# Start-up loads and the values' product of a pooled-attention layer with product-key memory: three issuers, four query signals, a product inside the first block

## The edit

Four things are changed. The first pair's tokens are loaded by SyncE before anything else, and not after setup. The weights, still loaded once seven tiles are zeroed, are issued by SyncE, ScalarE and GpSimd instead of by SyncE alone; the staging tiles of two of them move from the ring to slot 0 of the gathered rows, since the ring now holds the tokens. The queries are signalled after every second head (one bank), and VectorE waits bank by bank. The values' product moves out of prep into block 0, one half after each of two steps (steps 0 and 2, or 2 and 4 where a new list is made), in banks 4 and 7 in place of 0 to 3; what starts the blocks is now that the queries have been read, and the reader of the values waits at the end of the block.

```diff
+VALUES_AT, VALUES_AT_FRESH = (0, 2), (2, 4)
...
-        wpk_sb = ring[:, 0:4 * P].rearrange("p (g c) -> p g c", g=4)
-        pkb = ring[:, 4 * P:4 * P + 4 * 4 * NK].rearrange("p (g h k) -> p g h k", g=4, h=4)
+        early = g_rows[:, 0, :, :].rearrange("p x c -> p (x c)")
+        wpk_sb = early[:, 0:4 * P].rearrange("p (g c) -> p g c", g=4)
+        pkb = early[:, 4 * P:4 * P + 4 * 4 * NK].rearrange("p (g h k) -> p g h k", g=4, h=4)
...
+        wd_sp, wd_act, wd_pool = [], [(con[:, :], consts)], []
         for b, r in enumerate(both):
+            wd_sp += [(wkey2[r, r], w_key), (wqry2[r, r], w_qry), (vblk[r, b:b + 1], v_tok.unsqueeze(1)),
+                      (tokb[r, :], b_tok.unsqueeze(1)), (wkt[r, :], wkT), (bq[r, :], bqT)]
+            wd_act += [(wqh[r, :, r], wqvT[:, 0:512].rearrange("c (h w) -> c h w", h=H)),
+                       (wvf[r, :, b, :], wqvT[:, 512:1024].rearrange("c (h w) -> c h w", h=H)),
+                       (fan2[r, r], faninT), (wvb[r, :], wqvT[:, 1024:1536])]
+            wd_pool += [(wpk_sb[:, :, r], wpkT.rearrange("g p c -> p g c")),
+                        (wqd[:, :, r], wqT.rearrange("(h w) c -> w h c", h=H))]
+        wd_sp += [(pkb[32 * a:32 * a + 32, :, a, :], pkT[:, 32 * a:32 * a + 32, :].rearrange("g p k -> p g k"))
+                  for a in range(4)]
+        wd_act += [(bvf[:, :], b_qv[512:1024].partition_broadcast(P)),
+                   (bvb[:, :], b_qv[1024:1536].partition_broadcast(P)),
+                   (fb[:, :], b_fanin.partition_broadcast(P))]
+        wd_pool += [(wo2, wo.rearrange("(h w) n -> w h n", h=H))]
...
         @block.sync
+            tokens_in(0)
             sp.wait_ge(s["zeroed"], ZEROS)
-            for dst, src in wd:
+            for dst, src in wd_sp:
                 sp.dma_start(dst, src).then_inc(s["w_loaded"], 16)
-            sp.wait_ge(s["setup_done"], 1)
...
-                if now:
+                if now and near:
...
+                    tokens_in(p)
...
         @block.gpsimd
+            pool.wait_ge(s["zeroed"], ZEROS)
+            for dst, src in wd_pool:
+                pool.dma_start(dst, src).then_inc(s["w_sent"], 16)
...
         @block.scalar
+            act.wait_ge(s["zeroed"], ZEROS)
+            for dst, src in wd_act:
+                act.dma_start(dst, src).then_inc(s["w_loaded"], 16)
...
-                    act.wait_ge(s["vf_done"], p + 1)
+                    act.wait_ge(s["q_read"], p + 1)
...
         @block.tensor
-            pe.wait_ge(s["w_loaded"], 16 * len(wd))
+            pe.wait_ge(s["w_loaded"], W_LOADED)
+            pe.wait_ge(s["w_sent"], W_SENT)
...
                     ins = mm(s_of(h), wqh[:, h, :], x1t[:, 0:NW], start=True, stop=True)
-                ins.then_inc(s["q_ready"], 1)
+                    if h % 2:
+                        ins.then_inc(s["q_ready"], 1)
                 turn(unit)
-                pe.wait_ge(s["q_read"], p + 1)
-                for half in range(2):
-                    for i in range(2):
-                        ins = mm(psum[0:HT, 2 * half + i, :], x1t[:, half * HT:half * HT + HT],
-                                 wvf[:, 4 * i:4 * i + 4, :, :].rearrange("p h b w -> p (h b w)"), start=True, stop=True)
+                weigh(last)
+
+            def values(p, half):
+                for i, bank in enumerate((b4, b7)):
+                    ins = mm(bank[0:HT, :], x1t[:, half * HT:half * HT + HT],
+                             wvf[:, 4 * i:4 * i + 4, :, :].rearrange("p h b w -> p (h b w)"), start=True, stop=True)
                 ins.then_inc(s["vf_ready"], 1)
-                weigh(last)
...
                 if now:
-                    pe.wait_ge(s["vf_done"], p + 1)
+                    pe.wait_ge(s["q_read"], p + 1)
...
+                    if now and k == 0 and j in values_at:
+                        half = values_at.index(j)
+                        if half == 0:
+                            pe.wait_ge(s["tok_sub"], p + 1)
+                            if near:
+                                pe.wait_ge(s["sims_read"], q + 2 if fresh else 4 * (p - 1) + 2)
+                        else:
+                            pe.wait_ge(s["vf_done"], 2 * p + 1)
+                        values(p, half)
...
                 pe.wait_ge(s["ot_added"], n + 1)
+                pe.wait_ge(s["vf_done"], 2 * p + 2)
...
         @block.vector
-                dve.wait_ge(s["q_ready"], p + 1)
                 for h in range(H):
+                    if h % 2 == 0:
+                        dve.wait_ge(s["q_ready"], 4 * p + h // 2 + 1)
...
+            def values(p, half):
+                dve.wait_ge(s["vf_ready"], 2 * p + half + 1)
+                for i, bank in enumerate((b4, b7)):
+                    hs = slice(4 * i * C, 4 * (i + 1) * C)
+                    ins = V.tensor_tensor(
+                        vf[:, half, i * 512:(i + 1) * 512].rearrange("p (h b w) -> p h b w", h=4, b=2),
+                        bank[0:HT, :].rearrange("p (h b w) -> p h b w", h=4, b=2),
+                        bvf[0:HT, hs].rearrange("p (h w) -> p h w", h=4).unsqueeze(2).to_broadcast([HT, 4, 2, C]),
+                        ALU.add)
+                ins.then_inc(s["vf_done"], 1)
```

More of the change, by code:

```diff
@@ L143, in end @@
         assert self.n == self.per, (self.sem, self.n)
-TOK_LINKS, PREP_LINKS, BLK_LINKS, POST_LINKS, TOPK_LINKS, TILE_LINKS, SAVE_LINKS = 15, 14, 15, 10, 149, 3, 2
+TOK_LINKS, PREP_LINKS, BLK_LINKS, POST_LINKS, TOPK_LINKS, TILE_LINKS, SAVE_LINKS = 15, 11, 15, 10, 149, 3, 2
 SETUP_LINKS = 21
@@ L267, in build @@
         tri = con[0:HT, C_TRI:C_TRI + HT]
-        names = """zeroed w_loaded setup_dve setup_wc wc_ready setup_done
+        names = """zeroed w_loaded w_sent setup_dve setup_wc wc_ready setup_done
             x_loaded tok_proj tok_z tok_tanh tok_scores tok_sub tok_exp tok_var tok_sqrt tok_dve tok_done x1_done
@@ L285, in build @@
         both = [slice(0, C), slice(C, 2 * C)]
-        wd = [(con[:, :], consts)]
+        wd_sp, wd_act, wd_pool = [], [(con[:, :], consts)], []
         for b, r in enumerate(both):
[L288 to L301, removed]
+            wd_sp += [(wkey2[r, r], w_key), (wqry2[r, r], w_qry), (vblk[r, b:b + 1], v_tok.unsqueeze(1)),
[11 more added lines that the diff above has]
+        wd_pool += [(wo2, wo.rearrange("(h w) n -> w h n", h=H))]
+        W_LOADED, W_SENT = 16 * (len(wd_sp) + len(wd_act)), 16 * len(wd_pool)
         block = ctx.enter_context(nc.Block())
@@ L348, in _, with tokens_in @@
         def _(sp):
+            def tokens_in(p):
+                sp.dma_start(xt, xT[bass.ds(p, 1), :, :].rearrange("a p l -> p (a l)")).then_inc(s["x_loaded"], 16)
+                for hb in range(4):
+                    half, b = hb // 2, hb % 2
+                    src = bass.AP(x.tensor, p * (2 * L * C) + (b * L + half * HT) * C, [[C, HT], [1, WIN * C]])
+                    sp.dma_start(xw[:, hb * WIN * C:(hb + 1) * WIN * C], src).then_inc(s["x_loaded"], 16)
+            tokens_in(0)
             sp.wait_ge(s["zeroed"], ZEROS)
-            for dst, src in wd:
+            for dst, src in wd_sp:
                 sp.dma_start(dst, src).then_inc(s["w_loaded"], 16)
-            sp.wait_ge(s["setup_done"], 1)
             def iteration(p, now, near, far):
-                if now:
+                if now and near:
                     sp.wait_ge(s["tok_done"], p + 1)
@@ L625, in blk @@
                 bias = BIAS_AT if k or fresh else BIAS_AT_FIRST
+                values_at = VALUES_AT_FRESH if fresh else VALUES_AT
                 if now:
-                    pe.wait_ge(s["vf_done"], p + 1)
+                    pe.wait_ge(s["q_read"], p + 1)
                     pe.wait_ge(s["exps_done"], n + 1)
@@ L676, in blk @@
                                 pe.wait_ge(s["at_read"], 4 * n + 1)
+                                if k == 0:
+                                    pe.wait_ge(s["vf_done"], 2 * p + 2)
                             if lst and (k or now):
@@ L693, in blk, with attend @@
                 if now:
-                    attend(n, q, 4 * tile[0] + tile[1] if tile else None)
-            def attend(n, q, c):
+                    attend(p, n, q, 4 * tile[0] + tile[1] if tile else None)
+            def attend(p, n, q, c):
                 pe.wait_ge(s["v_done"], n + 1)
@@ L776, in _ @@
                 ch.link(V.memset(tile, 0.0))
-            dve.wait_ge(s["w_loaded"], 16 * len(wd))
+            dve.wait_ge(s["w_loaded"], W_LOADED)
             ch.wait()
@@ L921, in prep @@
                     pass
[L922 to L934, removed]
-                cn.end()
+                cn.end()
+            def values(p, half):
[8 more added lines that the diff above has]
+                ins.then_inc(s["vf_done"], 1)
             topc = Chain(dve, s["topk_dve"], TOPK_LINKS, s["dve_passed"])
@@ L1110, in blk @@
                             causal_pt(c, t, HEADS_AT.index(j - 3))
+                    if now and k == 0 and j - 1 in values_at:
```

(1 more changed line is left out.)

## What the kernel has to compute

```python
h = tok(x)                      # 9-token windows, softmax over the window -> 248 tokens
h = h + attn(layernorm(h))
h = h + ffn(layernorm(h))

def attn(x):                    # 8 heads of width 64
    v = x @ wqv_w.T + wqv_b     # gives q, vf, vb, each [b, t, 8, 64]
    k = x[:, :, None, :] * wk
    a = softmax(-sum(|q_s - k_t|) / 8 over s, with one zero row added)
    o = (a over s applied to vf) + (a over t applied to vb), summed over heads
    y = o * sigmoid(1.702 * o)
    return x + y @ fanin_w.T + fanin_b

def ffn(x):                     # product keys, 8 heads
    q = x @ Wq / 8
    top 16 of 64 x 64 pairs of half keys, softmax of the 16 scores
    k, v = weighted sums of 16 gathered rows of keys_table, values_table
    return causal_attention(q, k, v) @ Wo
```

## Baseline

| | |
|---|---|
| median of three runs | 5611.99 us (5609.26 to 5614.11) |
| the profiled execution's own time | 5619.32 us |
| its span in the profile | 5617.3 us |
| TensorE busy | 3716.0 us, 66% |
| VectorE busy | 3206.8 us, 57% |
| ScalarE busy | 3330.1 us, 59% |
| GpSimd busy | 3770.8 us, 67%, of which 3770.6 in the gathers of L391 |
| mean granted TensorE clock | 0.798 of full speed |
| chain that ended last, by engine | POOL 27%, PE 24%, ACT 18%, issue 16%, DVE 13% |

### Its profile

The page is one execution under the profiler, slowest core; times in us unless marked ns, Lnnn a source line. Parts: engine busy times, 40 slices in busy tenths (PEclk is TensorE's granted clock), DMA queues, the critical chain, the costliest instruction groups (busy, mean ns, idle before and its releaser), DMA issues.

```text
span 5617.3 us, 121513 instructions
## 1 busy us (share of the span) xinstructions
PE 3716.0 (66%) x49160; PEld 2424.3 (43%) x49160; DVE 3206.8 (57%) x9976; ACT 3330.1 (59%) x2902; POOL 3770.8 (67%) x3972
## 2 busy tenths in 40 slices
PE   4983777677766777677776777677767777333224
PEld 3552444444444444444444444444444444222213
DVE  4666664556657666566656666556656666334421
ACT  2652888487766777487756777487747777000000
POOL 0004776667777777777777777777777777777774
PEclk7996888788888888788878888788878888555555
DMA  1001111111121111211121111211121111111111
GB/s 27 2 11 30 54 51 45 51 44 53 55 64 52 55 53 55 62 54 54 54 63 53 54 53 55 62 54 54 54 62 53 53 54 55 53 54 53 53 53 35
DMA packets 144097, 282.13 MB, mean 50 GB/s; under 512 B 74512, under 2 KB 75664, under 8 KB 143504
## 3 DMA queue, kind: packets, MB, share of 16 engines
q0 software_dynamic: 126976, 260.30, 16.3%
q1 hardware_dynamic: 16528, 13.68, 0.8%
HBM read 272.71 MB, written 1.02 MB: 49 GB/s over the span
## 4 chain that ended last, share of the span: by engine, by line
POOL 27%; PE 24%; ACT 18%; issue 16%; DVE 13%; DMA 0%; SPq 0%; DVEq 0%; POOLq 0%; ACTq 0%; PEldq 0%
POOL g_rows L391 27%; ACT ring L440 17%; PE psum L636 12%; DVE at_eq L1001 2%; DVE at_eq L999 2%; PE psum L712 1%; PE psum L643 1%; PE psum L716 1%; PE psum L618 1%; DVE code L1003 1%; PE psum L534 1%; DVE ring L1066 1%; ACT sm L428 1%; PE psum L512 1%; DVE small L1030 1%
## 5 line engine op out<-in xcount | busy, mean ns | idle before, releaser
L391 POOL DMA_INDIRECT g_rows<-in_tables,idx x3968 | 3770.6, 950 | 1796.8 <-issue 1679.4
L440 ACT ACTIVATE ring<-qp,nx1t 128x1984 f32<-128x1984 f32 x1580 | 2932.2, 1941 | 277.5 <-DVE vf L926 170.5
L636 PE MATMUL psum<-ring,wpat 128*32 128x248 f32 x32768 | 2163.5, 425 | 839.3 <-ACT ring L440 615.4
L636 PEld LDWEIGHTS psum<-ring,wpat 128*32 128x32 f32 x32768 | 1144.3, 124 | 1755.0 <-ACT ring L440 658.7
L1066 DVE TENSOR_SCALAR ring<-qp,x1t 128x1984 f32<-128x1984 f32 x468 | 882.8, 1919 | 63.2 <-PE psum L636 53.9
L512 PE MATMUL psum<-g_rows,wz 128*32 128x128 f32 x7936 | 319.3, 304 | 588.6 <-DMA g_rows<-in_tables,idx 553.4
L428 ACT ACTIVATE sm<-psum,small 124x124 f32<-124x124 f32 (+1 forms) x256 | 103.8, 410 | 995.9 <-DVE small L1030 968.0
L831 DVE COPY acc<-psum 128x128 f32<-128x128 f32 (+1 forms) x256 | 73.5, 287 | 940.9 <-PE psum L512 931.4
L512 PEld LDWEIGHTS psum<-g_rows,wz 128*32 128x32 f32 x7936 | 261.3, 122 | 653.6 <-issue 598.4
L838 DVE COPY kvt<-psum 128x128 f32<-128x128 f32 (+1 forms) x256 | 72.5, 283 | 626.7 <-PE psum L521 610.7
L955 DVE FIND_INDEX8 ti<-tv,e_keys 124x8 uint32<-124x64 f32 (+1 forms) x1536 | 295.6, 214 | 1.3 <-issue 1.3
(11 more groups left out here) (168 smaller groups left out, 3507.5 us busy)
## 6 DMA issues: line engine op xcount, KB each, us to landing
g_rows<-in_tables,idx POOLq DMA_INDIRECT x3968
ring<-in_x SPq DMA_DIRECT2D x32, 279.0 KB
ring<-in_xT SPq DMA_DIRECT2D x8, 128.0 KB
out_h<-outb SPq DMA_DIRECT2D x32, 31.0 KB
wqh<-in_wqvT SPq DMA_DIRECT2D x2, 128.0 KB, 2.7
wvf<-in_wqvT SPq DMA_DIRECT2D x2, 128.0 KB, 2.7
wvb<-in_wqvT SPq DMA_DIRECT2D x2, 128.0 KB, 2.7
wqo<-in_wqT SPq DMA_DIRECT2D x2, 128.0 KB, 3.0
```

What stands on the lines that cost most here:

```text
L391: nc.gpsimd.indirect_dma_start(g_rows[:, u % SLOTS, i, :], None, tables, bass.IndirectOffsetOnAxis(idx[:, t, at_tok:at_tok + 1], 0))\
L440: ins = nc.scalar.activation(d[:, j % RING, g, :].rearrange("p (h a b) -> p h a b", h=H, a=QA), qp[:, :, :, :].rearrange("p a h b -> p h a ...
L636: ins = mm(s_of(h, slice(32 * g, 32 * g + 32)), wpat[:, h, 15 - j:47 - j], d[:, j % RING, g, h * NW:h * NW + NW], start=(j == 0 and h % 2 ...
```

## On the chip

Faster: a run takes 0.53% less time than it did.

| | before | with the change |
|---|---|---|
| median | 5613.05 us (5609.26 to 5616.49, 4 runs) | 5583.77 us (5581.72 to 5585.23, 4 runs) |
| ratio | | 0.9947, 95% interval 0.9932 to 0.9962 |
| the profiled execution's own time | 5619.32 us | 5581.72 us |
| its span | 5617.3 us | 5579.9 us |

The change takes 29 us off, 0.5%. The profiled execution of the kernel before was about 6 us slower than the median of its runs and that of the changed kernel 2 us faster, so the two traces, 37.4 us apart, overstate the gain by 8 us.

What follows compares the result with a forecast made beforehand. GpSimd's gathers were taken to set the pace from about 477 us, so only time before them or GpSimd's waits could be saved. Start 21, first pair 7, second 6, third 2: 5612 - 36 = 5576 us, range 5557 to 5594.

Steps and rivals of the forecast that it cites:

- The sum: Whole kernel: 21 + 7 + 6 + 2 = 36 us off, from 5612 to 5576 us.
- The start: Before the first projection: tokens load first, three issuers land weights, projection near 27 instead of 48.8 us, about 21 us off.
- the landing of the weights: At the start: three issuers land the weights at about 20 us, with setup again taking 6 us.
- the condition: At the start: the 21 us gain holds if the GpSimd-issued loads aren't slow.
- The first pair: Query additions overlap, product leaves the path to rectifying, 5 us given back: net about 7 us off.
- given back in block 0: First pair: the product, 6.4 us, now lies where TensorE is nearly full, so 5 us is lost again.
- The four signals: First pair's prep: three banks of the queries' additions overlap, about 2.7 us off the 3.64 us after the last query matmul.
- The second pair: The same shortening meets a GpSimd that waits for slots and lists: about 6 us off.
- The third pair and the later ones: Third pair about 2 us off; from then on 0.
- the gathers hide everything: After the third pair: GpSimd's gathers set the pace, 622 us a pair, so the change gains 0.
- The strongest way to a slower kernel: Weights land later, start gives nothing, block 0 delays second pair's lists and gathers some 10 us: about 5625 us; slower, 0.03.

Runs made afterwards that it cites:

- new start alone: Kernel before with only tokens loaded first and weights issued by three engines; queries signalled once, values' product in prep: 5602.45 us, ratio 0.9972.

## Looking back

### Why the prediction came out near, and which of its steps missed

The measured change is a gain of 29 us (5613.05 to 5583.77 us), 32 us when repeated beside another run of the kernel before. Its main causes are two of about equal size. The new start alone gives 15 us (5602.45 against 5617.92 us). The rest, 14 to 17 us, comes from a shorter stretch between projection and rectifying, 34.2 instead of 47.2 us in the first pair, by the four query signals and the product's move together. GpSimd, which sets the pace once it has begun, makes its first gather at 460.0 instead of 477.0 us and then waits 95.2 instead of 117.4 us for the other engines.

**The sum, 36 us, was right within 7 us, but by two errors that nearly cancel.** In the traces the start was over-sized by 8 to 10 us and the pairs from the third on under-sized by 8 to 12 us. That they nearly cancel is luck.

**The start, predicted 21 us, measured 11.4 us in the trace (12.6 us in a second trace of the changed kernel).** The step that failed is the landing of the weights, put at about 20 us; they landed at 31.4 us, later than the 27.8 us of the single issuer. I had named the condition (slow loads issued by GpSimd) but looked at the wrong issuer: GpSimd's five loads were issued by 8.7 us. It was ScalarE's and SyncE's issues that stood still, 7.12, 4.09 and 6.64 us for one each, behind the tokens' transfers. With SyncE's weights issued first and the tokens behind them the stalls were gone, the weights landed at 20.6 us, the projection started at 31.1 instead of 37.5 us, and the kernel took 5580.16 us beside 5617.92 us for the kernel before, 38 us less. Of the 6.4 us at the projection, 4.1 us were left when the second pair began. The 20 us were thus the right figure for three issuers, but for the opposite order of the loads. Whether SyncE alone would do as well with the tokens in front is not known, as no run has it so.

**The first pair, predicted 7 us, measured 5.6 us.** The mechanism held: prep shorter, part of it given back in block 0. Both terms were larger than predicted: 13.0 us off instead of 12, and 7.4 us given back over the pair instead of 5, 5.7 of them by the query correction after step 5 (the product itself 3.84 us). The second trace has 5.5 us; two other kernels with the same code for this pair have 3.3 and 3.8 us, so the size is known within some 2 us.

**The four signals, predicted as an overlap of 2.7 us.** As an overlap that is what they are: 2.6 us between the runs with one and with four signals where the product is in block 0. With the product in prep they took 4.5 us off the way from projection to rectifying in the first pair and 5.2 us in the second, because TensorE's idle stretch ahead of the product fell from 3.8 to 1.2 us, the granted clock stayed at 1.00 instead of falling to 0.58, and the product took 3.69 us instead of 6.35. The kernel took 12.3 us less (5602.45 to 5590.11 us), which this explains only in part. I had read the product's 6.4 us as its price; it was its price at near half the clock. For the combined change this doesn't matter, since the product leaves prep anyway. The two changes to prep don't add: from the start alone, the signals alone give 12 us and the move alone also about 12 us (27.4 against 15.5 us below the kernel before), and both give 14 to 17 us. The clock is not shown to be the reason: in the first pair the signals give 2.9 us with the product in prep and 3.7 us with it in block 0. Most of what doesn't add is in the second pair, where the signals give 6.6 us with the product in prep and 0.1 us with it in block 0.

**The second pair, predicted 6 us, measured 6.9 us.** Either of the two prep changes brings it from 582 to 575.4 us, both to 575.2 us. The size was right. The prediction laid it to a GpSimd that waits for slots and lists, and its waits for slots in this pair did fall, from 34.2 to 27.9 us; but why the pair takes one of two lengths, 582 or 575 us, is open.

**The third pair and the later ones, predicted 2 us and 0, measured 6.0 us and, to the end, 7.5 us (7.6 and 2.8 us in the second trace).** The step that failed is "the gathers hide everything". A pair's 496 gathers with their issue time take 622 us, but the pairs took 625 to 627 us: GpSimd still waits once or twice a pair for a list of keys, 2.7 to 6.2 us in 600 us in the kernel before and 1.6 to 4.4 us after, and a shorter prep shortens that wait. GpSimd's waits after its first gather fell from 117.4 to 95.2 us. Of the two prep changes it is the product's move that does it. In four traces with the product in block 0 the third pair takes 619.6 to 621.2 us and the fourth to seventh together 2498.0 to 2503.0 us; in four with it in prep it is 624.6 to 627.2 us and 2503.4 to 2505.7 us. With the product put back in prep from the third pair on the kernel took 5588.66 us, but its runs overlap with those of the full change, so the share of these pairs in the measured time isn't resolved.

**The strongest way to a slower kernel** (GpSimd's loads late, block 0 holding back lists) did not come about. Half of its premise did: the last weight came later than before, by 3.6 us, though it was one of ScalarE's, and the start gained all the same, because the tokens no longer had to be waited for.

### What to carry to other kernels

When loads are spread over several issuers, ask which transfers are already in flight: put what the first computation needs first and large later inputs behind, since an issuer can stand still for microseconds behind them, and look at single issue times in the trace. Two changes that shorten the same stretch should be priced together: either alone may reach the length at which something else holds. And an engine whose work and issue time fill 99% of a round (622 of 626 us here) hides only what its last small waits don't depend on; multiply such a wait by the number of rounds before writing zero.

### What the runs showed of the hardware

- One issue of a load took 0.40 to 0.65 us on SyncE's queue in the kernel before, and 0.41 to 0.71 us on ScalarE's with the weights in front of the tokens. With 1.24 MB of token loads (128 KB and four of 279 KB) ahead, single issues took 6.64, 7.12 and 4.09 us, ScalarE's although the tokens had been issued by SyncE.
- In the first two pairs, an idle stretch of 3.8 us of TensorE between two groups of matmuls was followed, in the kernel before and with the new start alone, by a granted clock of 0.57 or 0.58 over the next group, 6.3 to 6.4 us for eight matmul passes; one of 1.2 us, with four signals and the product in prep, by 1.00 and 3.7 us for the same work. The length of the idle stretch alone doesn't decide it: in later pairs of the kernel before, 3.69 us of idle were followed by 1.00 and 3.70 us, and 3.28 us by 0.68 and 5.36 us.
